# Graph attention: the three bf16 parts of a node's window row stored and loaded side by side

## The diff under test

The window tables become (nodes, 3 x terms) in place of (3, nodes, terms). Each is written by one store for the nodes and one for the rim, in place of three of each. A window load brings 22 rows of 102 bytes (18 with one head) into 22 partitions, in place of 66 rows of 34 (6) into 66. The one-hots in bf16 are made once, in place of three times side by side, so that the transposes give 22 partitions in place of 66. The product of K = 66 becomes three of K = 22 that accumulate in PSUM.

```diff
-        win0_d = dram("win0_d", (3, NW, K0), BF16)
-        win1_d = dram("win1_d", (3, NW, K1), BF16)
+        win0_d = dram("win0_d", (NW, 3 * K0), BF16)
+        win1_d = dram("win1_d", (NW, 3 * K1), BF16)
...
-        adw = sb("adw", [3 * WIN, 2, PAIRS, K0], BF16)
+        adw = sb("adw", [WIN, 2, PAIRS, 3 * K0], BF16)
...
-        ohb = sb("ohb", [EP, 2, TH, 3 * WIN], BF16)
-        oht = sb("oht", [3 * WIN, TH, EP], BF16)
+        ohb = sb("ohb", [EP, 2, TH, WIN], BF16)
+        oht = sb("oht", [WIN, TH, EP], BF16)
...
-                        eng.dma_start(adw[:, half, q, 0:k], spec["window"][:, ds(at + s0, WIN), :]).then_inc(adw_in[half], 16)
+                        eng.dma_start(adw[:, half, q, 0:3 * k], spec["window"][ds(at + s0, WIN), :]).then_inc(adw_in[half], 16)
...
             def store_windows(table, k):
-                for r in range(3):
-                    store(table[r, 0:N, :].rearrange("(t p) c -> p t c", p=NP_), nw3[:, :, r * k:(r + 1) * k])
-                    store(table[r, N:NW, :], nw3[0:WIN, 0, r * k:(r + 1) * k])
+                store(table[0:N, :].rearrange("(t p) c -> p t c", p=NP_), nw3[:, :, 0:3 * k])
+                store(table[N:NW, :], nw3[0:WIN, 0, 0:3 * k])
...
-                    eng.activation(ohb[:, half, :, :].rearrange("p t (r n) -> p t r n", r=3),
-                                   oh[:, half, :, :].unsqueeze(2).to_broadcast([EP, TH, 3, WIN]), ACT.Copy).then_inc(ohb_ready, 1)
+                    eng.activation(ohb[:, half, :, :], oh[:, half, :, :], ACT.Copy).then_inc(ohb_ready, 1)
                 eng.wait_ge(oht_ps, f)
-                eng.activation(oht[:, :, :], p_oht[0:3 * WIN, :, 0:EP], ACT.Copy).then_inc(oht_sb, 1)
+                eng.activation(oht[:, :, :], p_oht[0:WIN, :, 0:EP], ACT.Copy).then_inc(oht_sb, 1)
...
-                    last = eng.transpose(p_oht[0:3 * WIN, j, 0:EP], ohb[:, half, j, :], identb[0:EP, 0:EP])
+                    last = eng.transpose(p_oht[0:WIN, j, 0:EP], ohb[:, half, j, :], identb[0:EP, 0:EP])
...
-                    last = eng.matmul(p_adx[0:EP, j * k:(j + 1) * k], oht[:, j, :], adw[:, half, j // 2, 0:k],
-                                      start=True, stop=True)
+                    for r in range(3):
+                        last = eng.matmul(p_adx[0:EP, j * k:(j + 1) * k], oht[:, j, :], adw[:, half, j // 2, r * k:(r + 1) * k],
+                                          start=(r == 0), stop=(r == 2))
...
-                        eng.tensor_tensor(ohb[:, half, :, :].rearrange("p t (r n) -> p t r n", r=3),
-                                          iota_w[:, :].unsqueeze(1).unsqueeze(1).to_broadcast([EP, TH, 3, WIN]),
-                                          rel[:, :].unsqueeze(2).unsqueeze(2).to_broadcast([EP, TH, 3, WIN]),
+                        eng.tensor_tensor(ohb[:, half, :, :], iota_w[:, :].unsqueeze(1).to_broadcast([EP, TH, WIN]),
+                                          rel[:, :].unsqueeze(2).to_broadcast([EP, TH, WIN]),
                                           ALU.is_equal).then_inc(ohb_ready, 1)
```

## The computation

```python
msg = feat @ W
attn_src = msg @ a[:dh]
attn_dst = msg @ a[dh:]
scores = jax.nn.leaky_relu(attn_src[src] + attn_dst[dst], ALPHA)
scores = scores - scores.max()
e = jnp.exp(scores)
denom = jax.ops.segment_sum(e, dst, num_segments=n) + 1e-10
coef = e / denom[dst]
out = jax.ops.segment_sum(msg[src] * coef[:, None], dst, num_segments=n)
```

## The kernel as it stood

| | us |
|---|---|
| time, median of 3 | 8524.68 |
| the profiled execution: its time / its span | 8548.08 / 8546.5 |
| TensorE busy | 5496.2 (64%) |
| VectorE busy | 4855.4 (57%) |
| ScalarE busy | 3104.0 (36%) |
| GpSimd busy | 5132.7 (60%) |
| gathers of source rows, L573, 3200 of them | 3138.3 |
| first attention pass (eight heads) | from about 345 to 2600 |
| second attention pass (one head) | from about 3300 to 5540 |
| granted TensorE clock, 600 to 2600 / 3700 to 5400 us | 0.70 / 0.50 |

### Profiler output for the unedited kernel

How to read it: one execution, slowest core, us unless ns; L and a number is a source line. 1 busy time by engine, 2 the same in 40 slices (tenths; PEclk the granted TensorE clock), 3 DMA queues, 4 the chain that set the end, 5 groups by cost and what they waited for, 6 DMA issues and landing times.

```text
span 8546.5 us, 186968 instructions
## 1 busy us (share of the span) xinstructions
PE 5496.2 (64%) x45410; PEld 4094.7 (48%) x45411; DVE 4855.4 (57%) x14591; ACT 3104.0 (36%) x7548; POOL 5132.7 (60%) x4758
## 2 busy tenths in 40 slices
PE   3266666666665782656666566556588886688887
PEld 2154545555453462555555555545344443344444
DVE  5355555555555313666666666645566665455555
ACT  0011111111112003555555555531455554456565
POOL 1276767767671003777777777602677786677776
PEclk9977676766665555555555555555899998899999
DMA  3422222222223323222222222212455554444444
GB/s 88 42 56 69 56 72 54 67 59 56 70 56 106 118 81 27 49 49 48 49 49 49 49 49 49 43 30 73 100 122 124 124 124 110 104 116 116 116 115 107
DMA packets 734639, 649.38 MB, mean 76 GB/s; under 512 B 455874, under 2 KB 627487, under 8 KB 734234
## 3 DMA queue, kind: packets, MB, share of 16 engines
q0 software_dynamic: 194624, 386.92, 22.5%
q1 hardware_dynamic: 468324, 238.10, 11.0%
q10 hardware_dynamic: 71640, 23.81, 1.1%
HBM read 564.73 MB, written 83.23 MB: 76 GB/s over the span
## 4 chain that ended last, share of the span: by engine, by line
DVE 25%; DMA 18%; PE 18%; issue 17%; POOL 8%; SPq 5%; DVEq 4%; ACT 4%; ACTq 1%; POOLq 0%
DMA acc<-list_dst 9%; POOL acc L594 5%; PE psa L1296 5%; DMA rows<-t_gat,idx 5%; PE psc L1257 4%; POOL rows L573 3%; PE psa L1526 2%; SPq L863 2%; DVE acc L1586 2%; ACT ohb L1022 2%; DVE ohb L1669 1%; DVE acc L1638 1%; DMA t_gat<-acc 1%; DVEq L553 1%; DVE s_m L1693 1%
## 5 line engine op out<-in xcount | busy, mean ns | idle before, releaser
L573 POOL DMA_INDIRECT rows<-t_gat,idx x3200 | 3138.3, 981 | 1560.7 <-issue 994.6
L594 POOL DMA_INDIRECT acc<-t_part,acc x1400 | 1823.4, 1302 | 576.7 <-issue 468.0
L1296 PE MATMUL psa<-rhs,rows 128*128 128x176 f32 (+1 forms) x6400 | 1690.0, 425 | 4.8 <-DVEq L1778 2.7
L1124 ACT ACTIVATE acc<-psa 128x384 bf16<-128x384 f32 x3200 | 1290.0, 508 | 892.8 <-PE psa L1370 743.0
L1296 PEld LDWEIGHTS psa<-rhs,rows 128*128 128x128 f32 x6400 | 1527.2, 314 | 53.7 <-DVEq L1778 53.7
L1370 PE MATMUL psa<-den,rhs 125*32 125x384 bf16 x12800 | 795.2, 345 | 219.1 <-ACT acc L1124 171.2
L1284 PE MATMUL psc<-oh,wgt 128*8 128x22 f32 (+1 forms) x6400 | 275.0, 199 | 741.5 <-ACT wgt L1030 741.5
L1025 ACT ACTIVATE oht<-psc 66x1024 bf16<-66x1024 bf16 x406 | 413.8, 1019 | 877.0 <-PE psc L1257 877.0
L1030 ACT ACTIVATE wgt<-s_d 128x64 f32<-128x64 f32 (+1 forms) x400 | 94.8, 237 | 1682.3 <-DVE s_d L1694 1682.3
L1257 PE MATMUL psc<-identb,ohb 128*66 128x128 bf16 x3248 | 429.0, 312 | 386.9 <-DVE ohb L1669 263.1
L974 ACT ACTIVATE acc<-stg,acc 128x128 bf16<-128x128 f32 x1818 | 552.7, 387 | 196.4 <-issue 114.3
(11 more groups left out here) (332 smaller groups left out, 8535.3 us busy)
## 6 DMA issues: line engine op xcount, KB each, us to landing
rows<-list_src SPq DMA_DIRECT2D x200, 500.0 KB
rows<-t_gat,idx POOLq DMA_INDIRECT x3200
acc<-y_d SPq DMA_DIRECT2D x50, 1000.0 KB, 5.1
y_d<-stg SPq DMA_DIRECT2D x100, 250.0 KB, 2.0
acc<-t_part,acc POOLq DMA_INDIRECT x1400
acc<-t_sage SPq DMA_DIRECT2D x300, 62.5 KB
adw<-win_d SPq DMA_DIRECT2D x836, 2.2 KB
adw<-win_d SPq DMA_DIRECT2D x788, 0.4 KB
```

The source lines that it names most:

```text
L573: eng.indirect_dma_start(rows[:, j, 0:spec["width"]], None, spec["table"], bass.IndirectOffsetOnAxis(ap=idx[:, j:j + 1], axis=0)).then_inc ...
L594: eng.indirect_dma_start(h_prow[u][:, t, :], None, t_parts[layer], bass.IndirectOffsetOnAxis(ap=h_idx[u][:, t:t + 1], axis=0)).then_inc(h_ ...
L1124: eng.activation(h_rows[:, g, :], psa[:, g % 4, 0:D3], ACT.Copy).then_inc(hyb["ev"], 1)
L1296: last = eng.matmul(sums(half, q, h), rows[:, half * TH + j, 0:D], right, start=(j == 2 * q), stop=(j == 2 * q + 1))
```

## Measured

The edit saved 1.8% of the run time.

The changed kernel takes 8381.5 us (median of 8 runs, 8367.47 to 8388.74) against 8531.92 us of the kernel before in the same comparison (8519.93 to 8553.05). The ratio is 0.9824, 95% interval 0.9813 to 0.9834: 150 us less. The time lies in the range forecast; the likeliest value, 8350 us, was 31 us too low.

The account below looks back on a forecast made before the run. Two bounds: SyncE's window-store issue while every engine waits, and the passes (GpSimd's gathers in the first, the VectorE, ScalarE and TensorE chain in the second). 8525 - 123 - 57 + 5 = 8350 us; 8300 to 8405 eight times in ten.

Parts of the forecast that it names:

- The main cause: Window-table stores at either end of the node stages: one store in place of three, 64 + 59 = 123 us less.
- the issue goes by the number of pieces: SyncE's window-table stores: pieces differing five-fold in bytes cost nearly the same, so a third of the pieces saves two thirds.
- The second term: Second pass, one head: ScalarE's one-hot cast falls 0.64 to 0.35 us, twice in each of some 98 blocks, 57 us.
- GpSimd had room: Second pass: GpSimd's 1.35 us of excess wait for TensorE leaves room for the smaller cast's saving.
- The price of the added products: First pass: eight weight loads take 0.60 us, so sixteen more add 1.2 us a half-block, felt only at range ends.
- The strongest counter-case of the prediction: Added products on both passes' loop: 1.2 us in about 400 half-blocks, 480 us, giving 8825 us; slower had chance 0.03.
- The 5 us allowed for the ends of the node ranges: First pass: allowance of +5 us for the added weight loads, felt only at the ends of the five node ranges.
- the smaller one-hots and the added products sit in the slack of VectorE and TensorE there: First pass, eight heads: GpSimd's gathers run without waiting, so smaller one-hots and 8 to 24 products sit in slack.

## Review

### Why the prediction was right, and where it was not

**The main cause, forecast and shown.** The kernel became 150 us faster mainly because SyncE issues one large store for each window table in place of three, while every engine waits (in the trace before, the other four sit idle for 106 to 134 us around the first of these stages). The forecast was 123 us for this. Between the traces before and after, the two stages from the stores to the first gather shrank from 105.2 to 48.4 us and from 95.5 to 36.3 us, 116 us together. Putting three stores back into the changed kernel restored 105.1 and 94.3 us; making only this part of the change in the kernel before gave 108 us in the timed runs. The reading "the issue goes by the number of pieces" held roughly: 12,500 pieces of 6, 18 or 34 bytes took 28 to 32 us. It was too simple for the piece of 102 bytes, whose store took 37 to 40 us over six executions and not 32 us (38.9 us in the first trace of the change); that is nearly all of the 7 us by which this term was too large.

**The second term, forecast and shown.** In the pass with one head, ScalarE's cast of the one-hots (the rows of zeros and a one that mark each edge's node) was said to be on the loop of VectorE, ScalarE and TensorE twice a block, and to fall from 0.64 to 0.35 us, 57 us in all. It fell to exactly 0.35 us, and the pass from 2229.8 to 2168.0 us, 62 us less. With the cast alone made wide again the pass took 2226.1 us, although the loads and the transposes stayed the small ones. GpSimd had room, as said: its wait for TensorE shrank from 1.65 to 1.17 us and did not vanish.

**The price of the added products, mis-sized.** The forecast took 0.60 us for eight weight loads and made it 1.2 us for sixteen more. The 24 loads take 0.71 us together, and eight loads of the same K = 22, in a kernel with one product in place of three (it leaves out the second and third bf16 parts), take 0.26 us: sixteen more cost 0.45 us and not 1.2. The 0.60 us was not the price of eight loads. In the kernel before, too, most loads follow the last one after 27 ns, but the second comes 0.29 us behind the first (0.19 us in the second pass), in the groups that start while the float32 products of the sums still run. With K = 22 this step is 15 ns, so that from the first load to the first load of the following sums there are 0.74 us in place of 0.53 us in the first pass and 0.73 in place of 0.39 us in the second. The strongest counter-case of the prediction, 8825 us, rested on the price of 1.2 us and on products that stand on the loop. The kernel with one product in place of three ended both passes within 6 us of the changed kernel, so neither half of it holds. The 5 us allowed for the ends of the node ranges lie within what that kernel saved in the first pass, 3 to 6 us; they were an allowance and not worked out from the price.

**The first pass, where a step failed.** The prediction said that the smaller one-hots and the added products sit in the slack of VectorE and TensorE there, and allowed +5 us for the ends of the ranges. The pass became 11 to 14 us longer (2248.2 us against 2262.5 and 2259.4 us in two executions of the change). GpSimd's gathers bound this pass before and after, and they themselves became slower: 1632 of them took 1557.3 us before and 1580.2 us after, while the gaps between them shrank by 8.5 us. The cause is VectorE's new place in time, not its load. Its bf16 one-hots take 0.34 us in place of 0.71 us, so its next instructions come 0.37 us earlier against the gathers, and one gather of eight now starts 0.19 us after the start of a 0.53 us multiplication of two SBUF operands and is held 0.21 us, where before one was held 0.08 us. Making only these one-hots wide again brought eight gathers from 10.19 back to 10.06 us and the pass from 2262.5 to 2238.1 us: with more work for VectorE, the whole kernel took 8346 us (ratio to the kernel before 0.9790) and not 8381 or 8371 us (0.9824 and 0.9806 in the two comparisons of the change). That pass is 10 us shorter than in the kernel before, so the rest of the change gains there, and the held gather turns the gain into a loss. That the one-hots sit in slack was right of VectorE's own time and wrong of what its timing does to an engine that has none.

**The sum.** Forecast 175 us, measured 150 us and, in a second comparison, 163 us. Stage by stage: stores 116 for 123, second pass 62 for 57, first pass 14 lost for 5 lost. The stages behind the second pass have unchanged instructions and took between 2983 and 3020 us in eight profiled executions of seven kernels; this spread is larger than the 15 us between the sum of the stages and the timed 150 us, and it stays unexplained.

### What to carry to other kernels

Look for the stretches in which one queue's issue stands alone in the chain of waits: a store cut into 12,500 short pieces cost nearly the same here for pieces of 6 and of 34 bytes (28 to 32 us), so laying parts side by side removes whole stores. Where GpSimd's gathers run back to back, the order in time of VectorE's instructions can matter more than their length, and making VectorE faster can cost time; compare the durations of single gathers before and after, not only the sums. The price of more products should be read from the step between neighbouring loads, 27 ns here before and after, and not from the time of a whole group: the 0.60 us of eight loads held 0.29 us in which the second waited.

### What the runs showed of the hardware

**A gather waits for a running tensor_tensor of VectorE with both inputs in SBUF.** In the changed kernel 199 gathers started while L1709, a tensor_tensor with both inputs in SBUF, had on average 0.33 us left, and they took 0.20 us more than the usual 0.944 us; in the kernel before there were 203 with 0.21 us left, and 0.085 us more. What was left, less the added time, was 0.13 us in both, with a spread of 0.003 us. The longest case is in the second pass of the changed kernel, where the timeline has this:

```profile
4418.94 1.36 DVE L1572 TENSOR_TENSOR acc<-iota,acc 128x1152 bf16<-128x1152 bf16 x1
4419.15 1.97 POOL L573 DMA_INDIRECT rows<-t_gat,idx  x1 [0.30 <-issue]
```

1.15 us of the 1.36 were left, and the gather took 1.03 us more. Gathers that started under a reduction with 0.93 us left (L1585, 97 of them), or under an addition with one input in PSUM (L1775, 203 of them), took no longer than usual. The Trainium skill says on its page "SBUF — State Buffer", section "SBUF: two separate sides", that VectorE with two SBUF inputs and a GpSimd instruction that reads SBUF lock a shared pair of ports, and that the one which starts first keeps it for its whole instruction. Where VectorE comes first the trace agrees, less the 0.13 us above. On that page of the Trainium skill, section "Who interferes with whom", stands a probe in which tensor_tensor did not stall a DMA; for these indirect gathers the measured 1.97 us decides otherwise.

Where the gather comes first, VectorE does not wait for its end: 392 of the multiplications L1709 started over 0.2 us into a running gather and took 0.524 us, and the 31 that met no gather took 0.525 us. And a gather that starts right behind VectorE's instruction is not held; VectorE is, for a moment. This happens once a block in the second pass of the changed kernel:

```profile
4421.38 0.24 DVE L1691 TENSOR_TENSOR s_m<-s_l,pen 128x8 f32<-128x8 f32 x1
4421.42 0.94 POOL L573 DMA_INDIRECT rows<-t_gat,idx  x1 [0.30 <-issue]
```

All 97 gathers that started within 0.05 us behind this instruction took the usual 0.944 us, and the instruction 0.24 us in place of the 0.17 us of the others of its shape. The gathers that were held in this kernel had started 0.057 us or more behind VectorE's instruction.

**A group of weight loads of K = 66 is held at its start, and one of K = 22 is not.** All have 128 columns, and the median step from one load to the next is 26 to 28 ns for both K in both passes. The groups differ in their first steps alone. In the kernel before, 204 groups of the first pass and 196 of the second start while a float32 product of the sums (L1296) runs by the trace, and their second load comes 293 and 191 ns behind the first; in the changed kernel, with as many such groups, it comes 15 ns behind. In the 5 groups of K = 66 in the first pass with no such product running the step is 15 ns as well. Why K = 22 is not held was not tried. The Trainium skill states on "TensorE: Matmul & The Clock Gate", section "LDWEIGHTS (loading the stationary operand)", that only the number of columns counts and not K; the trace agrees, with a median of 104 ns for one load of K = 66 and 99 ns for one of K = 22.

**SyncE's issue of a window load** went from a median of 754 ns for 66 pieces to 295 ns for 22 of three times the length. It did not set the second pass: with these faster loads and only ScalarE's cast made wide again the pass took 2226.1 us, 4 us less than in the kernel before. At the start of the first pass eight loads took 5.57 us in place of 9.54 us; what this saves was not measured by itself.

**The granted clock** of TensorE in the first pass was 0.70 with 8 products of K = 66 a half-block, 0.58 to 0.61 in five executions with 24 of K = 22, and 0.68 with 8 of K = 22: more time at the lower of the two levels, 1.2 GHz, with the added products. It did not move the end, since GpSimd sets this pass.
